# A graph layer on one core: column numbers from a 16-bit table made on the chip

## The edit

All source indices are loaded into SBUF at once. Those of each pair's column tile are turned by TensorE into a table with a pair in a partition, as 16-bit integers; all but the first eight of a pair are stored times four, as byte offsets. Registers are loaded from that table, and the column is addressed in bytes. Six copies share a register instruction in place of three. The eight edges that SyncE fetches are now the first of the tile and not the last. The transfers of column numbers and of indices for each pair are gone.

```diff
-COL_GROUP = 3
+COL_GROUP = 6
+DVE_FROM = COL_ROWS + COL_ACT
+WORD = 4
+COL_MADE = 6
+TAB = (PAIRS + 2) // 2
...
-        idx_all = sb("idx_all", [P, EARLY * PT], I32)
-        idx = sb("idx", [P, AHEAD, PT], I32)
+        idx_all = sb("idx_all", [P, PAIRS * PT], I32)
...
-        col_src = sb("col_src", [1, SLOTS, P], I32)
+        col_f = sb("col_f", [P, 2 * TAB])
+        col_tab = sb("col_tab", [P, 2, P], U16)
...
-        def load_regs(eng, k, start, count):
+        def load_regs(eng, p, start, count):
+            row, half = p % TAB, p // TAB
             regs = [eng.alloc_register(f"col{next(col_regs)}") for n in range(count)]
             for n in range(0, count, 32):
-                eng.load(regs[n:n + 32], col_src[0:1, k, start + n:start + min(n + 32, count)])
+                eng.load(regs[n:n + 32], col_tab[row:row + 1, half, start + n:start + min(n + 32, count)])
             return regs
+        def column(eng, reg, scaled):
+            if not scaled:
+                return xdeg[0:D, bass.ds(eng.snap(reg, donate=True, min_val=0, max_val=N - 1), 1)]
+            at = eng.snap(reg, donate=True, min_val=0, max_val=(N - 1) * WORD, out_of_modulus=WORD)
+            return xdeg[0:D, :].bitcast(U8)[:, bass.ds(at, WORD)].bitcast(F32)
         def copy_batch(eng, copy, k, start, regs):
             for n in range(0, len(regs), COL_GROUP):
-                of = []
-                for reg in regs[n:n + COL_GROUP]:
-                    src = eng.snap(reg, donate=True, min_val=0, max_val=N - 1)
-                    of.append(xdeg[0:D, bass.ds(src, 1)])
+                of = [column(eng, reg, start + n + j >= COL_ROWS) for j, reg in enumerate(regs[n:n + COL_GROUP])]
                 for col in of:
                     eng.lower_ap(col)
                 for j, col in enumerate(of):
...
         def wait_cols(eng, p):
-            k = p % SLOTS
-            eng.wait_ge(col_src_in[k], col_loads(p))
+            if p == COL_FROM:
+                eng.wait_ge(cols_tabled, 4)
...
# SyncE, step
+                if (it, k) == (0, 2):
+                    sp.dma_start(idx_all[:, EARLY * PT:], srcT[:, EARLY * PT:PAIRS * PT]).then_inc(idx_last_in, 16)
-                if has_cols(p + SLOTS):
-                    load_cols(p + SLOTS, col_tile(p + SLOTS), P)
...
-                if EARLY <= p + AHEAD - 1 < PAIRS:
-                    load_idx(p + AHEAD - 1)
...
# TensorE, step
+                if it * SLOTS + k == COL_MADE + 1:
+                    pe.wait_ge(cols_listed, 2)
+                    for half in range(2):
+                        ins = nc.tensor.transpose(ps_node[0:TAB, half * P:(half + 1) * P], col_f[:, half * TAB:(half + 1) * TAB], ident[:, :])
+                    ins.then_inc(cols_turned, 1)
...
# VectorE, step
+                if p == COL_MADE + 2:
+                    dve.wait_ge(cols_turned, 1)
+                    for half in range(2):
+                        for at_c, scale in ((slice(0, COL_ROWS), 1.0), (slice(COL_ROWS, P), float(WORD))):
+                            nc.vector.tensor_scalar(col_tab[0:TAB, half, at_c], ps_node[0:TAB, half * P + at_c.start:half * P + at_c.stop],
+                                                    scale, None, ALU.mult).then_inc(cols_tabled, 1)
```

More of the change, by code:

```diff
@@ L25 @@
 I32 = mybir.dt.int32
+U16 = mybir.dt.uint16
+U8 = mybir.dt.uint8
 ALU = mybir.AluOpType
@@ L87 @@
 COL_TILE = PT - 1
+COL_ROWS = 8
 COL_ACT = 64
@@ L90 @@
 COL_DVE = 24
-COL_ROWS = 8
-AHEAD = 2 * SLOTS
-COL_GROUP = 3
+COL_GROUP = 6
[3 more added lines that the diff above has]
+TAB = (PAIRS + 2) // 2
 LAST_ROWS = TILES - 1
@@ L98 @@
 SUM_ROWS = -(-(N + P) // P) * P
-assert RAW + SLOTS < COL_FROM <= EARLY and EARLY % AHEAD == 0
+assert RAW + SLOTS < COL_FROM <= EARLY and COL_MADE + 4 < COL_FROM < SLOTS * LAG and N * WORD <= 2 ** 16
 assert SLOTS < RAW < 2 * SLOTS and sorted(ZEROS_ACT + ZEROS_DVE) == list(range(-(-(XN + 1) // XL)))
@@ L199, in gnn_kernel @@
         mb1b = onehot[:, 0, 0:H]
-        g_isrc, g_idst, g_iout = (idx[:, 0, i:i + 1] for i in range(3))
+        g_isrc, g_idst, g_iout = (idx_all[:, i:i + 1] for i in range(3))
         ps_pre = [pb(f"ps_pre{i}", [P, PW]) for i in range(2)]
@@ L235, in gnn_kernel @@
         idx_rest_in = sem("idx_rest_in")
-        idx_in = [sem(f"idx_in{i}") for i in range(AHEAD)]
+        idx_last_in = sem("idx_last_in")
         raw_got = [sem(f"raw_got{i}") for i in range(RAW)]
@@ L247, in gnn_kernel @@
         rhs_made = sem("rhs_made")
-        col_src_in = [sem(f"col_src_in{i}") for i in range(SLOTS)]
+        cols_listed = sem("cols_listed")
+        cols_turned = sem("cols_turned")
+        cols_tabled = sem("cols_tabled")
         cols_act = sem("cols_act")
@@ L421, in got @@
             return 16 * sum(gathers_of(q) for q in range(RAW, p + 1) if q % SLOTS == p % SLOTS)
-        def col_loads(p):
-            return 16 * sum(has_cols(q) for q in range(COL_FROM, p + 1) if q % SLOTS == p % SLOTS)
         def col_batches(p):
@@ L474, in wait_cols, with src_by_tile @@
             let(eng)
[L476 to L483, removed]
+        def src_by_tile(p, j, m):
+            return bass.IndirectOffsetOnAxis(ap=idx_all[0:m, p * PT + j:p * PT + j + 1], axis=0)
         HALVES = (slice(0, DFIRST * PT), slice(DFIRST * PT, NG * TILES))
@@ L550, in load_pair @@
                 sp.dma_start(dst_t[0:WIN, k, 0:count], here.broadcast_to([WIN, count])).then_inc(dst_b_in[k], 16)
[L552 to L556, removed]
             win_regs = []
@@ L596, in _ @@
                     load_window(PREP, 0, PREP)
-                    sp.dma_start(idx_all[:, FIRST * PT:], srcT[:, FIRST * PT:EARLY * PT]).then_inc(idx_rest_in, 16)
+                    sp.dma_start(idx_all[:, FIRST * PT:EARLY * PT], srcT[:, FIRST * PT:EARLY * PT]).then_inc(idx_rest_in, 16)
             sp.wait_ge(fits_ready, 1)
@@ L609, in step @@
                 p = it * SLOTS + k
-                if has_cols(p + SLOTS):
-                    load_cols(p + SLOTS, col_tile(p + SLOTS), P)
-                if p + SLOTS == PAIRS:
-                    load_cols(p + SLOTS, TILES, TAIL)
-                if EARLY <= p + AHEAD - 1 < PAIRS:
-                    load_idx(p + AHEAD - 1)
                 if has_rows(p + PREP):
                     load_rows(p + PREP, (k + PREP) % SLOTS)
[L619 to L625, removed]
             def load_rows(p, k):
-                sp.wait_ge(col_src_in[k], col_loads(p))
+                if p == COL_FROM:
+                    sp.wait_ge(cols_tabled, 4)
                 sp.wait_ge(hsum_made, p - SLOTS + 1)
@@ L633, in load_rows @@
                 let(sp)
-                regs = [sp.alloc_register(f"row{next(col_regs)}") for n in range(COL_ROWS)]
-                sp.load(regs, col_src[0:1, k, P - COL_ROWS:P])
-                for n, reg in enumerate(regs):
+                for n, reg in enumerate(load_regs(sp, p, 0, COL_ROWS)):
                     src = sp.snap(reg, donate=True, min_val=0, max_val=N - 1)
-                    q = P - COL_ROWS + n
-                    sp.dma_start(gath[q:q + 1, k, COL_TILE * H:PW], table_src[bass.ds(src, 1), :]).then_inc(rows_in[k], 16)
+                    sp.dma_start(gath[n:n + 1, k, COL_TILE * H:PW], table_src[bass.ds(src, 1), :]).then_inc(rows_in[k], 16)
             sp.wait_ge(consts, 1)
@@ L716, in _ @@
                 for j in range(PT):
-                    pool.indirect_dma_start(raw(r, j), None, x, src_by_tile(r, r % SLOTS, j, P)).then_inc(raw_got[r], 16)
+                    pool.indirect_dma_start(raw(r, j), None, x, src_by_tile(r, j, P)).then_inc(raw_got[r], 16)
             pool.wait_ge(fits_ready, 1)
@@ L728, in step @@
                     pool.wait_ge(hsum_made, p - SLOTS + 1)
-                if not p_early(p):
-                    pool.wait_ge(idx_in[p % AHEAD], ((p - EARLY) // AHEAD + 1) * 16)
+                if p == EARLY:
+                    pool.wait_ge(idx_last_in, 16)
                 let(pool)
                 for j, m in tiles_of(p)[0:gathers_of(p)]:
-                    pool.indirect_dma_start(gath[0:m, k, j * H:(j + 1) * H], None, table_src, src_by_tile(p, k, j, m)).then_inc(gathered[k], 16)
+                    pool.indirect_dma_start(gath[0:m, k, j * H:(j + 1) * H], None, table_src, src_by_tile(p, j, m)).then_inc(gathered[k], 16)
             with pool.If(fit == 1):
@@ L1009, in _, with first_regs @@
             act_regs = []
-            def first_regs(p, k):
+            def first_regs(p):
                 wait_cols(act, p)
-                act_regs.append(load_regs(act, k, 0, COL_LOAD))
+                act_regs.append(load_regs(act, p, COL_ROWS, COL_LOAD))
             def relu_raw(p):
@@ L1046, in step @@
                     if p + 2 == COL_FROM:
[L1047 to L1052, removed]
+                        first_regs(p + 2)
+                    held = act_regs.pop() + load_regs(act, p + 2, COL_ROWS + COL_LOAD, COL_LOAD)
+                    copy_batch(act, nc.scalar.copy, to, COL_ROWS, held)
```

(29 more changed lines are left out.)

## The program it belongs to

```python
def _mlp(x, W1, b1, W2, b2):
    return jax.nn.relu(x @ W1 + b1) @ W2 + b2
msg_in = jnp.concatenate([nodes[row], nodes[col], edge_features], axis=-1)
messages = _mlp(msg_in, mW1, mb1, mW2, mb2)
aggregated = jax.ops.segment_sum(messages, col, num_segments=nodes.shape[0])
upd_in = jnp.concatenate([nodes, aggregated], axis=-1)
...
x = _layernorm(x + _mlp(upd_in, uW1, ub1, uW2, ub2))
```

## The kernel as it stood

| what | before |
|---|---|
| median of three runs | 3010.83 us (3007.52 to 3013.54) |
| profiled execution: its time, its span | 3002.53 us, 3000.7 us |
| busy: TensorE, VectorE, ScalarE, GpSimd | 60%, 56%, 56%, 46% |
| column copies on ScalarE | 12,500, 1335.5 us busy, 987.3 us idle before them |
| column copies on VectorE | 10,928, 825.0 us busy, 439.0 us idle before them |
| gathers from the table by GpSimd (L733, `idx`) | 1,340, 1267.4 us busy |
| DMA packets | 177,920, of them 106,060 under 512 B |

### Profiler output for the unedited kernel

The page is one execution under the profiler, slowest core; times in us unless marked ns, Lnnn a source line. Parts: engine busy times, 40 slices in busy tenths (PEclk is TensorE's granted clock), DMA queues, the critical chain, the costliest instruction groups (busy, mean ns, idle before and its releaser), DMA issues.

```text
span 3000.7 us, 64050 instructions
## 1 busy us (share of the span) xinstructions
PE 1806.3 (60%) x8812; PEld 1639.9 (55%) x8812; DVE 1668.5 (56%) x12315; ACT 1665.5 (56%) x13237; POOL 1388.2 (46%) x1479
## 2 busy tenths in 40 slices
PE   2465556555567566566556656566656566566566
PEld 2464545555556556556456556555556565555565
DVE  2235555555555555555555655555555555555555
ACT  1115556565556556556556556555556556556555
POOL 6434444444444444444444444444444444444442
PEclk6676566676565665665665665666565656656657
DMA  4432222222222222222222222222222222222221
GB/s 108 135 81 77 73 75 75 74 76 74 75 75 75 74 75 76 74 75 76 74 73 78 78 69 76 74 72 78 74 72 79 74 74 77 74 74 76 74 76 36
DMA packets 177920, 229.23 MB, mean 76 GB/s; under 512 B 106060, under 2 KB 126791, under 8 KB 177037
## 3 DMA queue, kind: packets, MB, share of 16 engines
q1 hardware_dynamic: 122356, 124.96, 15.2%
q0 software_dynamic: 46880, 94.53, 12.2%
q10 hardware_dynamic: 8254, 5.59, 0.8%
HBM read 215.26 MB, written 9.60 MB: 75 GB/s over the span
## 4 chain that ended last, share of the span: by engine, by line
issue 38%; DVE 28%; DVEq 12%; ACT 12%; another core or an unknown queue 5%; PE 3%; ACTq 2%; SPq 0%; DMA 0%
DVE col_x L465 20%; DVEq L452 10%; ACT col_x L465 10%; DVE hid L1212 4%; DVE lhs L1191 1%; DVE xdeg L1238 1%; ACTq L452 1%; PE ps_sum L869 1%; DVEq L463 1%; PE ps_pre L847 1%; ACT hid L1027 1%; DVE agg L1237 1%; DVE onehot L1183 0%; DVEq L1222 0%
## 5 line engine op out<-in xcount | busy, mean ns | idle before, releaser
L733 POOL DMA_INDIRECT gath<-table_src,idx x1340 | 1267.4, 946 | 1428.3 <-DVE hid L1212 989.4
L465 ACT COPY col_x<-xdeg 64x1 f32 x12500 | 1335.5, 187 | 987.3 <-issue 981.6
L847 PE MATMUL ps_pre<-rhs,lhs 128*128 128x128 f32 x3226 | 729.5, 417 | 841.1 <-remote 727.4
L847 PEld LDWEIGHTS ps_pre<-rhs,lhs 128*128 128x128 f32 x3226 | 677.8, 320 | 880.0 <-remote 761.8
L465 DVE COPY col_x<-xdeg 64x1 f32 x10928 | 825.0, 138 | 439.0 <-issue 427.9
L869 PE MATMUL ps_sum<-onehot,hid 128*128 128x96 f32 x3322 | 614.7, 361 | 256.6 <-issue 138.8
L869 PEld LDWEIGHTS ps_sum<-onehot,hid 128*128 128x128 f32 x3322 | 582.6, 270 | 300.2 <-issue 283.9
L1191 DVE TENSOR_SCALAR_CACHE_REDUCE lhs<-lhs,place 96x1024 f32<-96x1024 int32 x208 | 264.3, 1271 | 223.6 <-issue 112.4
L1238 DVE TENSOR_TENSOR xdeg<-xdeg,ps_sum 1x96 f32 x208 | 52.6, 253 | 460.7 <-issue 459.5
L1212 DVE TENSOR_TENSOR hid<-ps_pre,gath 128x1024 f32<-128x1024 f32 x202 | 246.3, 1219 | 69.1 <-issue 57.6
L1027 ACT ACTIVATE hid<-hid 128x1024 f32<-128x1024 f32 x202 | 211.7, 1048 | 14.0 <-DVE hid L1212 5.3
(11 more groups left out here) (110 smaller groups left out, 642.4 us busy)
## 6 DMA issues: line engine op xcount, KB each, us to landing
lhs<-in_dst_dram SPq DMA_DIRECT2D x207, 384.0 KB
lhs<-in_edgeT_dram SPq DMA_DIRECT2D x207, 128.0 KB
gath<-table_src SPq DMA_DIRECT2D x1552, 0.5 KB
gath<-table_src,idx POOLq DMA_INDIRECT x1340
table_src<-gath SPq DMA_DIRECT2D x12, 512.0 KB, 5.5
xwin<-in_xT_dram SPq DMA_DIRECT2D x208, 24.0 KB
col_src<-in_srcT_dram SPq DMA_DIRECT2D x195, 0.5 KB
idx<-in_srcT_dram SPq DMA_DIRECT2D x192, 4.0 KB
```

Of the source, the lines that this page charges most:

```text
L465: ins = copy(col_x[:, k, start + n + j:start + n + j + 1], col)
L733: pool.indirect_dma_start(gath[0:m, k, j * H:(j + 1) * H], None, table_src, src_by_tile(p, k, j, m)).then_inc(gathered[k], 16)
L847: mm = nc.tensor.matmul(to[0:m, j * H:(j + 1) * H], lhs[:, k, j * P:j * P + m], rhs[:, k, :], start=True, stop=not by_cols)
```

## A guess before measuring

The prediction took the queues of VectorE and ScalarE to set the pace: 3,011 us less 80 for register instructions and 60 for register loads gives about 2,870 us, between 2,710 and 2,985.

## Measured

The kernel now needs 36.9% more time.

The changed kernel takes 4118.07 us (median of 8 runs, 4114.5 to 4131.49) against 3008.2 us before in the same comparison (8 runs, 3004.54 to 3013.77): a ratio of 1.3691, 95% interval 1.3672 to 1.371. It is slower by 1,110 us. The profiled execution took 4119.46 us, its span is 4117.7 us.

What follows compares the result with a forecast made beforehand.

Steps and rivals of the forecast that it cites:

- What bounds the kernel: By-column pairs, 14.06 us each: no engine's arithmetic bounds them; what VectorE and ScalarE must get through their queues sets the pace.
- The price of a 16-bit load: Register loads on ScalarE and VectorE: half-width numbers may load faster, or no differently if time goes by numbers; counted 60 us.
- The way to end slower: VectorE's two loads a pair: 16-bit numbers take half as long again, 312 us, half showing; about 3,085 us; slower 0.09.
- Register instructions: Column copies' address preparation: 23 to 12 a pair on ScalarE, 19 to 10 on VectorE; about 160 us, 80 reaching the end.
- fewer instructions help where the queues crawl: Stretches with one copy every 0.71 us, double across a register instruction: fewer instructions help there too; no separate size given.
- The transfers: Two transfers a pair leave SyncE; priced at nothing.

## Review

### Why the prediction was wrong

The prediction was 2,870 us, faster, with a range from 2,710 to 2,985 us; the time is 4,118 us.

**What bounds the kernel: right.** The prediction had the queues of VectorE and ScalarE setting the pace, by all that they must get through and not by arithmetic alone. It is by that path that the kernel became slower: there are 7% fewer instructions in the profile and the column copies take as long each as before, but the loads that block the two queues are longer.

**The price of a 16-bit load: the step that failed, and the main cause.** The prediction said that half-width numbers may load faster, or as fast if the time goes by numbers, and counted 60 us for it. In fact a number takes 220 ns to load when it is 16 bits wide and 63 ns when it is 32 bits wide. This is read from VectorE's loads of 24 and of 32 numbers: 5,345 and 7,109 ns after the change, 1,600 and 2,102 ns with the same table made 32 bits wide; the eight numbers between them take the difference. The two loads of one pair (ns min/median/max), first after the change:

```profile
L455 DVEq TENSOR_LOAD <-col_tab x2: 5345/6227/7109, 2023.0 to 2030.3; - x2
```

and then with a 32-bit table and the rest of the change kept:

```profile
L455 DVEq TENSOR_LOAD <-col_tab x2: 1600/1851/2102, 2905.0 to 2913.1; - x2
```

ScalarE's four loads of sixteen went from 4 x 1.02 = 4.1 us a pair to 4 x 3.48 = 13.9 us, VectorE's two from 3.7 to 12.8 us (medians of 5.50 and 7.32 us), while a pair went from 14.06 to 19.73 us ((4,085.9 - 239.5) / 195). So about 5.7 of the 9.8 us by which ScalarE's loads grew in a pair reached the end. Part of the rest lies where ScalarE had crawled before, with one copy in about 0.7 us: steps of 0.65 to 0.8 us from one column copy to the next number 803 in the trace before and 143 after. That width and nothing else did it was shown from both sides: the changed kernel with a 32-bit table is faster than before (2982.76 against 3040.73 us, 0.9798), and the kernel before with 16-bit numbers alone is as slow as the change (ratio 1.3681 against 1.3691). Why a narrower number takes longer to load is shown by no run.

The Trainium skill's page "Runtime: NRT & Kernel Launch", section "Instruction fetch mechanics", gives about 200 ns for each register of a load, even for many at once; that these loads are from HBM stands in the page's section "Terms". The 16-bit loads here, from SBUF, come near it at 220 ns; the 32-bit ones, at 63 ns, do not, and the measurement decides.

**The way to end slower: named, and mis-sized.** The prediction named longer loads as the strongest way to the other side, but at half as long again and half of it hidden, 3,085 us. They became 3.4 times as long. It also reckoned both of VectorE's loads in a pair at the common median of 1.61 us, where the two take 1.60 and 2.10 us. Nothing in the trace before held the price of a 16-bit load, because all its loads are 32 bits wide. A range that ends at 2,985 us with an unknown price on the two queues that set the pace was too narrow, and the chance of 0.09 for slower too small.

**Register instructions: counted right, priced too high.** The prediction took about 160 us of register instructions from each engine and let half, 80 us, reach the end. The counts fell as computed, 23 to 12 a pair on ScalarE and 19 to 10 on VectorE. With a 32-bit table the whole change brought 58 us (3040.73 to 2982.76 us), and six addresses in each register instruction in place of three 44 of them (3026.7 to 2982.8 us). Their length alone does not account for this. Byte offsets make an instruction for three addresses shorter, 57 ns on VectorE where the kernel before needed 93, which takes VectorE's from 342 to 211 us in all; this and the missing transfers together brought 14 us, while VectorE's loads grew by 19 us in all. Six in place of three takes them from 211 to 174 us, only 37 us, and brought 44. That agrees with the prediction's remark that fewer instructions help where the queues crawl: steps of 1.35 to 1.55 us between two of ScalarE's column copies, double the usual step there, number 313 with three addresses and 140 with six.

**The transfers: priced at nothing, and worth little.** DMA packets fell from 177,920 to 122,271. With a 32-bit table and three addresses, missing transfers and shorter register instructions together are worth 0.5% (ratio 0.9949); their shares were not taken apart.

**Whose loads cost it.** The chain that ended last ran through ScalarE in the changed kernel, which reads as if VectorE had slack. It had none. With the 16-bit loads on ScalarE alone the kernel took 4068.24 us, with them on VectorE alone 4076.79 us, in one run each (before, on the same two chips, 3040.73 and 3014.37 us). The chain names one of two paths of nearly equal length. With the loads of one engine short again, little of the loss came back.

### What to carry to other kernels

A register load stands in the queue of its engine like any instruction, and what stands behind it waits; in a profile it is idle time "by issue", so price loads by their own rows and add them to the engine's work. Before numbers are narrowed to save space or bytes, measure one load of the new width: here the same list cost 3.4 times as much. When a chain runs through one of two engines that meet every round, move the suspected cost to each of them alone before calling the other one slack.

### What the runs showed of the hardware that was not expected

A register load from SBUF costs about 63 ns a number at 32 bits (16 in 1.04 us) and about 220 ns at 16 bits (16 in 3.48 us), on ScalarE and on VectorE alike. The Trainium skill's page "DMA: Bandwidth & Descriptors", section "Latency and other measured facts", gives a floor of about 600 ns for a register load; here VectorE's loads of four 32-bit numbers, from another list in the kernel before, took 345 ns, and the measurement decides:

```profile
L1222 DVEq TENSOR_LOAD <-start_i x52: 341/345/365, 111.5 to 2977.2; - x52
```

Loads of 4, 8, 24 and 32 such numbers took 345, 599, 1,602 and 2,103 ns on VectorE, so the time goes by the count, with about 95 ns on top (an estimate from these four).

The place of a list matters little: 16-bit loads of sixteen took 3.37 us from one partition (median, in the kernel before with 16-bit numbers) and 3.48 us from a table with a pair in a partition (median; 3.36 to 3.70 us).

There are stretches in which the queues of ScalarE and VectorE crawl at one instruction in about 0.7 us. With a 32-bit table they are still there, while GpSimd issues its gathers:

```profile
1533.01 0.95 POOL L716 DMA_INDIRECT gath<-table_src,idx_all  x1 [0.30 <-issue]
1533.08 0.19 ACT L473 COPY col_x<-xdeg 64x1 f32 x1 [0.48 <-issue]
1533.82 0.19 ACT L473 COPY col_x<-xdeg 64x1 f32 x1 [0.54 <-issue]
1534.27 0.94 POOL L716 DMA_INDIRECT gath<-table_src,idx_all  x1 [0.30 <-issue]
1534.54 0.19 ACT L473 COPY col_x<-xdeg 64x1 f32 x1 [0.53 <-issue]
```

A copy of 0.19 us then comes every 0.7 us. That they coincide with gathers is only seen, and not everywhere: in the same trace ScalarE makes 39 copies in 4.12 us from 1517.06 us on, with gathers issued from 1518.07 us. No run here took the gathers away, and what slows the queues stays open.
